# A twelfth one-hot table for half of the samples, a new step order, and another order of the last stores and loads

### What is the reference?

```python
# 512 samples, 26 ids each, tables of 1000 to 125000 rows x 128 float32, dense 512x128
e = stack([tbl_f[ids[:, f]] for f in range(26)], axis=1)          # 512 x 26 x 128
combined = concatenate([dense[:, None, :], e], axis=1)             # 512 x 27 x 128
g = einsum('bfd,bgd->bfg', combined, combined)
z = g[:, iu, ju]                                                   # pairs iu < ju, 351 of them
h = concatenate([z, dense], axis=1)                                # 512 x 479
h = maximum(h @ W_top1 + b_top1, 0)                                # 479 x 512
h = maximum(h @ W_top2 + b_top2, 0)                                # 512 x 256
y = h @ W_top3                                                     # 512 x 1
```

### Which lines change?

Table twelve (1250 rows, so 10 row blocks) becomes a one-hot table for tiles 2 and 3 alone: for tiles 0 and 1 it is still gathered. So two of the 60 gathers and two transposes go, and one `back` pass, one table load, one spreading of ids, one high and low part and one set of one-hot rows of half width come. ScalarE copies the ids of a table down one place earlier in its order. The list of steps is a new one, expanded below. In SyncE's loop the load of the last tile's first half comes behind the store of its second half, and each store has its own semaphore. The second layer uses the other half of its PSUM banks.

```diff
@@ -35,13 +35,13 @@
 ROWS = [1000, 1000, 12500, 125000, 1000, 1250, 12500, 1000, 12500, 12500, 1250, 12500, 1000, 1250,
         1250, 1000, 1000, 12500, 12500, 1250, 1250, 12500, 1250, 1000, 1000, 1250]
 N_FULL = 11
-N_LATE = 0
+N_LATE = 1
 N_ONEHOT = N_FULL + N_LATE
 SPLIT = N_FULL - 2
 ONEHOT = sorted(range(len(ROWS)), key=lambda f: ROWS[f])[:N_ONEHOT]
 GATHERED = ONEHOT[N_FULL:] + [f for f in range(len(ROWS)) if f not in ONEHOT]
 ORDER = [0] + [1 + f for f in ONEHOT[:N_FULL] + GATHERED]
-SIZES = [(4, 4, 4, 3), (4, 4, 4, 3), (4, 4, 4, 2, 1), (4, 4, 4, 2, 1)]
+SIZES = [(4, 4, 4, 3), (4, 4, 4, 3), (4, 4, 3, 2, 1), (4, 4, 3, 2, 1)]
 
 
 def group(t, g):
...
@@ -223,6 +220,17 @@
 
         def ktiles(j):
             return ROWS[ONEHOT[j]] // TR
+
+        def samples(j):
+
+            return BACK if j >= N_FULL else slice(0, TILES * P)
+
+        def reuse(engine, j):
+
+            if j >= N_FULL:
+                engine.wait_ge(s_back, j - 2 - SPLIT + 1)
+            elif j >= 2:
+                engine.wait_ge(s_ohused, 2 * (j - 1))
 
         def half_rows(j, half):
             return half * (ktiles(j) // 2), (half + 1) * (ktiles(j) // 2)
...
@@ -293,16 +301,28 @@
             sp.dma_start(b2_sb[:], b2.to_broadcast([P, H2])).then_inc(s_w2, 16)
             sp.dma_start(w3_sb[:], w3.to_broadcast([P, H2])).then_inc(s_w2, 16)
             sp.wait_ge(s_ones, 1)
+
+            def store(t, half):
+
+                sp.wait_ge(s_z, HALVES * t + half + 1)
+                sp.dma_start(z_dram[t, half], z[:, t % 2, half]).then_inc(s_store[t % 2][half], 16)
+
+            def load(t, half):
+
+                sp.wait_ge(s_store[t % 2][half], 16 * (t // 2 + 1))
+                if t >= 2 and half == 0:
+                    sp.wait_ge(s_h1m, 2 * (t - 1))
+                sp.dma_start(zt[0:ZP, t % 2, half].rearrange("p q c g -> p q (c g)"), pair_rows(t, half)
+                             ).then_inc(s_zt[t % 2], 16)
+
             for t in range(TILES):
-                for half in range(HALVES):
-                    sp.wait_ge(s_z, HALVES * t + half + 1)
-
-                    sp.dma_start(z_dram[t, half], z[:, t % 2, half]).then_inc(s_store[t % 2], 16)
-                    sp.wait_ge(s_store[t % 2], 32 * (t // 2) + 16 * (half + 1))
-                    if t >= 2 and half == 0:
-                        sp.wait_ge(s_h1m, 2 * (t - 1))
-                    sp.dma_start(zt[0:ZP, t % 2, half].rearrange("p q c g -> p q (c g)"), pair_rows(t, half)
-                                 ).then_inc(s_zt[t % 2], 16)
+                store(t, 0)
+                if t < TILES - 1:
+                    load(t, 0)
+                store(t, 1)
+                if t == TILES - 1:
+                    load(t, 0)
+                load(t, 1)
             sp.wait_ge(s_y, TILES)
             sp.dma_start(out.rearrange("(p t) o -> p (t o)", t=TILES), y_sb[:]).then_inc(s_out, 16)
             sp.wait_ge(s_out, 16)
...
@@ -328,7 +348,7 @@
 
                 if j >= 2:
                     pe.wait_ge(s_near_ids, j - 1)
-                nc.tensor.matmul(id_ps[j % 2][0:TR, :], pick_sb[:, j, :], ids_f16[:], start=True, stop=True
+                nc.tensor.matmul(id_ps[j % 2][0:TR, samples(j)], pick_sb[:, j, :], ids_f16[:, samples(j)], start=True, stop=True
                                  ).then_inc(s_idb, 1)
 
             def pass_rows(j, half, o, some_ids):
...
@@ -494,19 +514,17 @@
                 act.wait_ge(s_near_ids, j + 1)
                 if j >= 2:
                     act.wait_ge(s_oha, j - 1)
-                nc.scalar.activation(distance[:, j % 2, :], ids_near[:, j % TB, :], ACT.Abs,
+                nc.scalar.activation(distance[:, j % 2, samples(j)], ids_near[:, j % TB, samples(j)], ACT.Abs,
                                      bias=const_sb[0:TR, C_NEG + k - 1:C_NEG + k]).then_inc(s_dist, 1)
-                if 2 * j >= OHB:
-                    act.wait_ge(s_ohused, 2 * (j + 1) - OHB)
+                reuse(act, j)
                 act.wait_ge(s_dist, j + 1)
-                nc.scalar.activation(onehot[:, (2 * j + 1) % OHB, k // 2 - 1, :], distance[:, j % 2, :], ACT.Relu,
+                nc.scalar.activation(onehot[:, (2 * j + 1) % OHB, k // 2 - 1, samples(j)], distance[:, j % 2, samples(j)], ACT.Relu,
                                      bias=1.0, scale=-1.0).then_inc(s_oha, 1)
 
             def part_hi(j):
 
                 act.wait_ge(*loaded(j))
-                if j >= 2:
-                    act.wait_ge(s_ohused, 2 * (j - 1))
+                reuse(act, j)
                 nc.scalar.activation(table_hi[:, j % 2, 0:ktiles(j), :], table[:, j % TB, 0:ktiles(j), :],
                                      ACT.Copy).then_inc(s_hi, 1)
 
...
@@ -521,17 +539,22 @@
             act.wait_ge(s_const, 16)
             share(0)
             first_hi(1)
+            ids_down(1)
             n = 0
             for s in steps:
-                if s[0] in ("onehot", "front") and s[1] + 1 < N_ONEHOT:
-                    ids_down(s[1] + 1)
+                if s[0] in ("onehot", "front") and s[1] + 1 < N_FULL:
                     part_hi(s[1] + 1)
                     share(s[1] + 1)
+                if s[0] in ("onehot", "front") and s[1] + 2 < N_ONEHOT:
+                    ids_down(s[1] + 2)
                 if s in moves or s[0] == "back" and s[2] == 1:
                     n = moved(s)
                     if n not in by_dve:
                         act.wait_ge(*filled(n))
                         nc.scalar.activation(column_out(n), column_in(n), ACT.Copy).then_inc(s_act, 1)
+                    if s[0] == "back" and s[2] == 1 and N_FULL <= s[1] + 2 < N_ONEHOT:
+                        part_hi(s[1] + 2)
+                        share(s[1] + 2)
                 elif s[0] == "mlpz" and s[2] == 1:
                     t = s[1]
                     act.wait_ge(s_h1m, 2 * t + 1)
...
@@ -577,12 +599,14 @@
                 dve.wait_ge(s_near_ids, j + 1)
                 for half in range(2):
                     h = 2 * j + half
-                    if h >= OHB:
+                    if j >= N_FULL:
+                        reuse(dve, j)
+                    elif h >= OHB:
                         dve.wait_ge(s_ohused, h - OHB + 1)
                     for c in range(k // 2 - 1 if half else k // 2):
                         row = half * (k // 2) + c
                         last = nc.vector.tensor_scalar(
-                            onehot[:, h % OHB, c, :], ids_near[:, j % TB, :], float(row), None, ALU.is_equal)
+                            onehot[:, h % OHB, c, samples(j)], ids_near[:, j % TB, samples(j)], float(row), None, ALU.is_equal)
                         if j == 0:
                             last.then_inc(s_oh0, 1)
                     if j:
...
@@ -592,17 +616,19 @@
             prepare(0)
             n = 0
             for s in steps:
-                if s[0] in ("onehot", "front") and s[1] + 1 < N_ONEHOT:
+                if s[0] in ("onehot", "front") and s[1] + 1 < N_FULL:
                     prepare(s[1] + 1)
                 if s in moves:
                     n = moved(s)
                     if n in by_dve:
                         dve.wait_ge(*filled(n))
                         nc.vector.tensor_copy(column_out(n), column_in(n)).then_inc(s_dve, 1)
+                elif s[0] == "back" and s[2] == 1 and N_FULL <= s[1] + 2 < N_ONEHOT:
+                    prepare(s[1] + 2)
                 elif s[0] == "gram" and (s[2] + 1) % (SUBS // HALVES) == 0:
                     t, half = s[1], s[2] * HALVES // SUBS
                     if t >= 2:
-                        dve.wait_ge(s_store[t % 2], 32 * (t // 2))
+                        dve.wait_ge(s_store[t % 2][half], 16 * (t // 2))
                     last_half = (t, half) == (TILES - 1, HALVES - 1)
                     pieces = (slice(0, GH // 2), slice(GH // 2, GH)) if last_half else (slice(0, GH),)
                     for i, some in enumerate(pieces):
...
```

More of the change, by code:

```diff
@@ L64 @@
 SCHEDULE = """
[L65 to L73, removed]
+    onehot onehot onehot group onehot group onehot group onehot group onehot onehot group onehot group front
+    back group front back gram gram gram back group back gram gram gram gram gram gram back group group back
+    mlpd mlpz group gram gram gram gram group mlpz mlpz mlpz group gram gram gram gram gram gram mlpd mlp2 mlp2
+    mlp2 mlp2 group group mlpz mlpz mlpz gram gram gram gram gram group mlpz mlp2 group group mlpd gram gram
+    gram gram mlpz mlp2 mlp2 mlpz gram gram gram gram mlpz mlp2 mlpz mlp2 mlp2 mlpd mlp2 mlp2 mlpz mlpz mlpz
+    mlpz mlp2 mlp2 mlp2 mlp2
 """
@@ L187, in build @@
         s_near, s_z = sem("s_near"), sem("s_z")
-        s_store = [sem(f"s_store{i}") for i in range(2)]
+        s_store = [[sem(f"s_store{i}_{half}") for half in range(HALVES)] for i in range(2)]
         s_zt = [sem(f"s_zt{i}") for i in range(2)]
@@ L465, in _ @@
                         pe.wait_ge(s_h1d, t + 1)
```

(13 more changed lines are left out.)

### What did one profiled run look like?

The page is one execution under the profiler, slowest core; times in us unless marked ns, Lnnn a source line. Parts: engine busy times, 40 slices in busy tenths (PEclk is TensorE's granted clock), DMA queues, the critical chain, the costliest instruction groups (busy, mean ns, idle before and its releaser), DMA issues.

```text
span 105.9 us, 3480 instructions
## 1 busy us (share of the span) xinstructions
PE 98.0 (93%) x1487; PEld 82.1 (78%) x1487; DVE 56.2 (53%) x139; ACT 49.9 (47%) x86; POOL 63.1 (60%) x65
## 2 busy tenths in 40 slices
PE   4999979999999999999999979999999999994691
PEld 1346847878888888899899969999989999993690
DVE  5799959998988997999401133303031210621011
ACT  3494869999899897998130103143010451100010
POOL 5677777787777777778777777777777200000000
PEclk9999999999999999999999999999999999999999
DMA  2889997755763869998212354443225310103100
GB/s 53 231 228 296 259 243 175 242 180 138 228 197 99 256 182 269 234 210 299 55 50 56 99 130 103 126 117 91 51 59 130 96 37 6 47 3 84 32 6 1
DMA packets 10947, 14.28 MB, mean 135 GB/s; under 512 B 6018, under 2 KB 7938, under 8 KB 10932
## 3 DMA queue, kind: packets, MB, share of 16 engines
q1 hardware_dynamic: 8844, 10.01, 34.8%
q0 software_dynamic: 1920, 3.94, 14.2%
q10 hardware_dynamic: 168, 0.11, 0.6%
HBM read 13.13 MB, written 0.92 MB: 133 GB/s over the span
## 4 chain that ended last, share of the span: by engine, by line
PE 69%; DMA 15%; DVE 4%; SPq 4%; ACT 2%; issue 2%; ACTq 0%; DVEq 0%
PE h_ps L349 16%; PE gram L423 14%; PE ring L349 14%; PE h_ps L452 10%; DMA table<-tbl 8%; PE h_ps L466 5%; DMA z_dram<-z 5%; PE ring L401 5%; PE h_ps L440 3%; SPq L277 2%; DVE onehot L584 2%; DMA zt<-z_dram 2%; ACT table_hi L510 2%; PE h_ps L401 2%; PE h_ps L331 1%
## 5 line engine op out<-in xcount | busy, mean ns | idle before, releaser
L318 POOL DMA_INDIRECT emb<-tbl,ids_sb x60 | 61.7, 1028 | 19.1 <-issue 18.0
L584 DVE TENSOR_SCALAR onehot<-ids_near 125x512 fp32r<-125x512 f32 x81 | 30.4, 432 | 2.0 <-ACT ids_near L488 1.9
L534 ACT ACTIVATE cols<-ring 128x512 f32<-128x512 f32 (+3 forms) x21 | 10.5, 520 | 20.7 <-PE ring L401 14.0
L423 PE MATMUL gram<-cols 128*27 128x28 f32 x960 | 16.9, 236 | 0.8 <-issue 0.7
L423 PEld LDWEIGHTS gram<-cols 128*27 128x27 f32 x960 | 15.0, 145 | 2.6 <-issue 1.4
L614 DVE COPY z<-gram 128x224 f32<-128x224 f32 (+1 forms) x8 | 3.0, 377 | 25.9 <-PE gram L423 25.9
L571 DVE TENSOR_TENSOR table_lo<-table,table_hi 125x512 fp32r<-125x512 f32 (+1 forms) x22 | 15.5, 705 | 1.4 <-issue 1.1
L349 PE MATMUL ring<-onehot,table_hi 125*128 125x512 f32 (+1 forms) x60 | 15.7, 368 | 0.1
L452 PE MATMUL h_ps<-zt,w1z_sb 126*128 126x128 f32 (+1 forms) x96 | 13.0, 283 | 2.4 <-DMA zt<-z_dram 2.4
L349 PE MATMUL ring<-onehot,table_lo 125*128 125x512 f32 (+1 forms) x60 | 15.0, 357 | 0.1
L349 PE MATMUL h_ps<-onehot,table_hi 125*128 125x512 f32 (+1 forms) x52 | 13.4, 365 | 0.7 <-ACT table_hi L510 0.6
(11 more groups left out here) (38 smaller groups left out, 71.2 us busy)
## 6 DMA issues: line engine op xcount, KB each, us to landing
table<-tbl SPq DMA_DIRECT2D x8, 448.0 KB
table<-tbl SPq DMA_DIRECT2D x2, 560.0 KB
emb<-tbl,ids_sb POOLq DMA_INDIRECT x60, 3.9
z_dram<-z SPq DMA_DIRECT2D x8, 112.0 KB
w1z_sb<-w1z SPq DMA_DIRECT2D x1, 756.0 KB
zt<-z_dram SPq DMA_DIRECT2D x8, 94.5 KB
cols<-dense SPq DMA_DIRECT2D x2, 256.0 KB, 6.6
w_sb<-w SPq DMA_DIRECT2D x1, 512.0 KB
```

Source lines behind the costliest of these rows:

```text
L318: nc.gpsimd.indirect_dma_start(emb[:, t, n, :], None, tables[f], bass.IndirectOffsetOnAxis(ap=ids_sb[:, t, f:f + 1], axis=0),).then_inc(s_ ...
L423: last = nc.tensor.matmul(into[32 * q:32 * q + NF, NC * g:NC * (g + 1)], cols[:, 0:NF, at], cols[:, :, at], start=True, stop=True, tile_po ...
L534: nc.scalar.activation(column_out(n), column_in(n), ACT.Copy).then_inc(s_act, 1)
L584: last = nc.vector.tensor_scalar(onehot[:, h % OHB, c, :], ids_near[:, j % TB, :], float(row), None, ALU.is_equal)
```

### How fast was the old version?

| | |
|---|---|
| median of 3 executions | 107.54 us (106.58 to 107.54) |
| profiled execution: its time, its span | 107.92 us, 105.9 us |
| TensorE matmuls | 98.0 us busy, 93% of the span |
| GpSimd | 63.1 us busy, 60 gathers |
| VectorE, ScalarE | 56.2 us, 49.9 us busy |
| granted TensorE clock | 1.00 |

### Did it help?

Change in run time: +4.3%.

| | before | changed |
|---|---|---|
| median of 10 executions each | 110.16 us (106.58 to 113.14) | 113.84 us (110.98 to 116.0) |
| ratio changed to before, 95% interval | | 1.0432 (1.0283 to 1.058) |
| profiled execution, its span | 107.92 us, 105.9 us | 112.17 us, 110.4 us |
| TensorE matmuls | 98.0 us, 93% | 98.9 us, 90% |
| TensorE waits for `zt` | 2.4 us, once | 4.6 us, three times |

The kernel became slower, by 4.3% or about 4.5 us, where 0.5 us less (107.0 us) had been forecast and 108.4 us was the upper end of the range. Executions of one and the same kernel differ by several us here, so what counts is the ratio, which leaves out those more than 1.5% above the fastest of their kernel, and not the medians.

What follows compares the result with a forecast made beforehand. TensorE's own work was taken to bound the kernel from 15.5 to about 96.5 us, then a 2.4 us wait for the last `zt` and a fixed tail. +2.3 - 2.0 - 0.8 = -0.5 us gave 107.0 us, range 105.5 to 108.4.

Steps and rivals of the forecast that it cites:

- The step that failed: From the first one-hot matmul at 15.5 us to about 96.5 us, TensorE has hardly a gap; its own work sets the time.
- The way to a slower kernel that the prediction named: Runs of `gram` stall as before or twice, last store takes 3.1 us: about 109 us; slower by over 1% 0.14.
- the invisible waits: TensorE waiting for nothing visible, 0.72 us in a run of six `gram` steps; half counted as gained, within -0.8 us.
- fewer switches between kinds of work: On TensorE: some tenths of a us gained, together with ids that come down earlier, within the -0.8 us.
- The added one-hot pass: TensorE's `back` pass of ten rows, high and low: twenty matmuls about 2.4 us; with ids and missing transposes +2.3 us.
- the last wait: TensorE's 2.4 us wait for the last `zt`: some 0.4 us left by store order and a fifth second-layer step, -2.0 us.
- the 1.8 us of the term: Last tile, load behind both stores: store and load of the second half follow its `z` directly, about 1.8 us earlier.
- GpSimd's gathers: Two fewer end GpSimd's work about 2.5 us earlier; TensorE did not wait for gathers, so this only keeps the new order from waiting.

### Why was the prediction wrong?

**The step that failed** was that from 15.5 to 96.5 us TensorE's own work alone sets the time, so that only the last tile's trip of `z` over HBM had to be looked at. That was read from the trace of the old list and carried over to a new one. In the old list 7.4, 8.1 and 4.8 us of other work stood on TensorE between the moment when VectorE began to write the second half of `z` of tile 0, 1 and 2 and that tile's first `mlpz`, and this covered the trip. In the new list it is 4.7, 5.0 and 4.7 us, and the trip took 6.6, 5.8 and 6.6 us from the same moment to the landing of `zt`. The way to a slower kernel that the prediction named, about 109 us, had the last store and the invisible waits in it, and not these three trips.

**The main cause** of the slower kernel is that in tiles 0, 1 and 2 the trip of `z` to HBM and back as `zt` is no longer over when the first `mlpz` wants it. TensorE waits 1.88, 0.76 and 1.97 us for it, 4.6 us in all, where the kernel before waited 2.4 us once. With `zt` loaded ahead from an array that needs no store, and the rest as in the change, the kernel took 0.977 of the time before instead of 1.043.

**Why the trip is over too late** differs by tile. In tile 2 the work in between is as long as before, 4.7 against 4.8 us, so it is not that the list left less of it; the reason is SyncE's order, which the change altered for the last tile alone: store, load, store, load, where each load waits for its store. VectorE had written the second half of `z` at 88.27 us; its store was issued at 89.99 us, behind the load of the first half, which had itself waited 3.11 us for the first half's store. From the timeline of the changed kernel:

```profile
86.49 0.32 SPq L308 DMA_DIRECT2D z_dram<-z  x1
...
87.86 0.41 DVE L642 COPY_PREDICATED z<-const_sb,gram 128x224 f32<-128x224 int32 x1
...
89.62 0.33 SPq L315 DMA_DIRECT2D zt<-z_dram  x1
89.99 0.45 SPq L308 DMA_DIRECT2D z_dram<-z  x1
...
94.13 0.94 PE L472 MATMUL h_ps<-zt,w1z_sb 127*128 127x128 f32 x6 [1.97 <-DMA zt<-z_dram]
```

In tiles 0 to 2 of the old list the two halves were written 3.7 to 3.9 us apart, and the order cost nothing; the new list runs the last five `gram` steps of tiles 0 and 2 together, so their halves are written 2.1 and 1.8 us apart. Tile 0 has both: its second store is issued 1.1 us late, and 2.7 us of the work in between are gone. In tile 1 no store was held up (`z` written at 77.66 us, store issued at 77.68 us): its 0.76 us come from the list, which took 3 us out of the work in between, and from a store of 2.73 us; with both stores first that store took 2.27 us and the wait was 0.23 us.

With both stores ahead of both loads in every tile, one small edit of the changed kernel, the waits for `zt` fell from 4.6 to 0.5 us and the ratio from 1.043 to 1.002 (0.996 to 1.008). So the new list costs little once SyncE's order is mended, and that order cost nothing in tiles 0 to 2 of the old list; together they make most of the loss. The Trainium skill, in "DMA: Bandwidth & Descriptors", section "Anatomy of one DMA — SWDGE (gpsimd) path", says that a semaphore wait of a DMA happens on the issuing sequencer before dispatch and not in the DMA engines. The trace agrees, for stores that SyncE issues: the finished half's store in tile 2 was issued 1.7 us late though it depended on nothing but its `z`.

**The invisible waits** were put at half of the old 0.72 us, because the new list has two runs of six `gram` steps, the place of the old wait. They were 2.2 us, and the place did not hold: 0.67 us came in a run of three steps, 1.24 us in a run of four, 0.28 us in one of the runs of six and none in the other. In the same list they shrank to 0.9 us with both stores first and to nothing without the round trip, so the list alone does not make them, and about 1.5 us of the loss came beside the waits for `zt`. Part of this can be chance: two executions of one kernel, with the table in the old list, showed 1.1 and 0.5 us. No run shows the tenths that were counted for fewer switches between kinds of work.

**The other terms.** The added one-hot pass was put at 2.3 us, with about 0.6 us for five matmuls. The rows it went by start 0.68 and 0.81 us apart, the second with a wait in between; in the changed kernel the twenty matmuls took 1.30 and 1.27 us, so that the pass cost about 2.5 us, with 0.1 us for the ids and 0.2 us back for the two transposes. The times fit this but don't prove it: in the kernel before with the last tile's stores first the ratio is 0.9952, with the table in the old list added 1.0154, 2.0% or about 2.2 us more, but between these two traces the last wait also grew by 1.2 us.

The last wait was put 2.0 us shorter; it is gone altogether, but not for the reason given. In the new list the first half's `z` of the last tile is stored at 93.16 us and the second half's some 6 us later, so its load could have stood between them as before, and 4.7 instead of 4.1 us of work follow the last `gram`. By this trace the list removed the wait and SyncE's new order had nothing to do there; no run tested that alone. In the old list that order does shorten the wait, from 2.4 to 0.7 us, near the 1.8 us of the term, but the whole kernel's ratio of 0.9952 (0.9886 to 1.0017) does not show such a gain. That GpSimd's gathers do not hold TensorE up held.

**The sum again, from the two traces:** +2.5 us for the pass, +4.6 us for `zt` in tiles 0 to 2, -2.4 us for the last wait, +1.5 us of invisible waits, and -1.1 us ahead of the first `gram` (it starts at 52.61 instead of 54.02 us, 0.3 us of which is a group that moved behind it). That is +5.1 us; the spans differ by 4.5 us, and the rest was not followed up. The -1.1 us are mostly no gain of the change: with the last tile's stores first and nothing else changed, the first `gram` started at 53.13 us.

### What carries over to other kernels?

When a list of steps is laid out anew, the waits that the old trace does not show have to be worked out again: for each value that leaves the engine and comes back, take the time of its trip from the trace and compare it with the work that now stands in between. In the loop of this kernel, which issues store, load, store, load in order, the second store waits for the first's landing; that was harmless until the two halves were ready close together. An order mended where the last wait stood should be mended wherever the same loop runs.

### What did the runs show of the hardware that was not expected?

The waits of TensorE for nothing visible differed between runs with one and the same list. In the changed kernel TensorE stood for `zt` until 67.39 us, and 106 matmuls into the following `gram` steps it stopped for 1.24 us. Timeline of TensorE in the changed kernel, then with both stores first, then without the round trip:

```profile
67.39 0.94 PE L472 MATMUL h_ps<-zt,w1z_sb 127*128 127x128 f32 x6 [1.88 <-DMA zt<-z_dram]
68.16 0.49 PE L421 MATMUL ring<-const_sb,emb 128*128 128x128 f32 x3
68.59 1.86 PE L443 MATMUL gram<-cols 128*27 128x28 f32 x106
71.68 0.53 PE L443 MATMUL gram<-cols 128*27 128x28 f32 x22 [1.24 <-issue]
```

```profile
66.07 0.94 PE L469 MATMUL h_ps<-zt,w1z_sb 127*128 127x128 f32 x6
66.84 0.49 PE L418 MATMUL ring<-const_sb,emb 128*128 128x128 f32 x3
67.27 1.90 PE L440 MATMUL gram<-cols 128*27 128x28 f32 x106
70.09 0.53 PE L440 MATMUL gram<-cols 128*27 128x28 f32 x22 [0.93 <-issue]
```

```profile
65.03 0.83 PE L475 MATMUL h_ps<-zt,w1z_sb 127*128 127x128 f32 x6
65.70 0.49 PE L424 MATMUL ring<-const_sb,emb 128*128 128x128 f32 x3
66.13 2.20 PE L446 MATMUL gram<-cols 128*27 128x28 f32 x128
```

Without the round trip the same 128 matmuls run through. With both stores first TensorE hardly stood for `zt` (that `mlpz` began 1.12 us after `mlpd`, against 0.89 us without the round trip), and yet it stopped after the same 106 matmuls. So the stand alone does not explain the stop.

The page counts 12 packets of instructions, 0.20 MB, on a DMA queue of their own. By the DMA view, cut into stretches of 1 us, one of them (packets, MB, share of 16 engines) was moved between 69 and 70 us in the changed kernel:

```profile
q8 instruction: 1, 0.02, 5.8%
```

between 67 and 68 us with both stores first:

```profile
q8 instruction: 1, 0.02, 8.5%
```

and between 65 and 66 us without the round trip:

```profile
q8 instruction: 1, 0.02, 8.3%
```

That is 1.6 to 2.6 us after the first `mlpz` began (67.39 us), 0.9 to 1.9 us (66.07 us) and within 1 us (65.03 us); the stops were 1.24 us, 0.93 us and none. So the later the packet, the longer the stop. It would fit that a run of many short matmuls overtakes the fetch of TensorE's next instructions. But this is read from the times of three runs alone: whose instructions the packet held is not recorded, why it came late is open, and no run was made to test it.
